# ScalarE's Softplus for the step width of a Mamba layer, and new orders of work

## What was changed

One Softplus of ScalarE, read from PSUM, writes `dt`. Abs, Exp, Tanh, the three Squares and the four VectorE products per half are gone, with their constants, signals and the polynomial on the host. A step `soft_set` runs a Softplus on one column into a spare tile. The orders of all four engines are new.

```diff
-                if step == "s":
-                    dve.wait_ge(s_spe.sem, s_spe.at(b, h + 1))
-                    dve.scalar_tensor_tensor(s.sp_e[:, h, :], s.sp_t[:, h, :], 1.0, s.sp_e[:, h, :],
-                                             ALU.add, ALU.mult).then_inc(s_sps.sem, 1)
-                if step == "dt":
-                    dve.wait_ge(s_spq.sem, s_spq.at(b, h + 1))
-                    link(dve, s.steps, dve.scalar_tensor_tensor(s.u[:, h, :], s.u[:, h, :], RESTS[1], s.sp_e[:, h, :],
-                                                                ALU.add, ALU.mult))
-                    link(dve, s.steps, dve.scalar_tensor_tensor(s.sp_t[:, h, :], s.sp_t[:, h, :], LEAD * RESTS[0],
-                                                                s.u[:, h, :], ALU.add, ALU.mult))
-                    dve.scalar_tensor_tensor(s.dt[:, h, :], bank[:, s.low + h, :], 0.0, s.sp_t[:, h, :],
-                                             ALU.max, ALU.add).then_inc(s_dt.sem, 1)
...
-                if step == "abs":
+                if step == "soft_set":
+                    act.wait_ge(s_pool_stages.sem, s_pool_stages.at("constants"))
+                    act.activation(spare_act[:, 2 * b + 1:2 * b + 2], minus_half[:, 0:1], ACT.Softplus)
+                if step == "soft":
                     act.wait_ge(s_dtp.sem, s_dtp.at(b, h + 1))
-                    act.activation(s.sp_abs[:, h, :], bank[:, s.low + h, :], ACT.Abs).then_inc(s_abs.sem, 1)
-                if step == "exp":
-                    act.wait_ge(s_abs.sem, s_abs.at(b, h + 1))
-                    act.wait_ge(s_pool_stages.sem, s_pool_stages.at("constants"))
-                    act.activation(s.sp_e[:, h, :], s.sp_abs[:, h, :], ACT.Exp, scale=-1.0)
-                    act.activation(s.sp_t[:, h, :], s.sp_abs[:, h, :], ACT.Tanh, bias=half_ln2[:, 0:1], scale=0.5) \
-                        .then_inc(s_spe.sem, 1)
-                if step == "s2":
-                    act.wait_ge(s_sps.sem, s_sps.at(b, h + 1))
-                    link(act, s.scalar_steps, act.activation(s.dt[:, h, :], s.sp_e[:, h, :], ACT.Square, scale=0.25))
-                    act.activation(s.u[:, h, :], s.dt[:, h, :], ACT.Square, bias=poly_bias[:, 1:2])
-                    act.activation(s.sp_t[:, h, :], s.dt[:, h, :], ACT.Square, bias=poly_bias[:, 0:1],
-                                   scale=LEAD ** 0.5).then_inc(s_spq.sem, 1)
+                    act.activation(s.dt[:, h, :], bank[:, s.low + h, :], ACT.Softplus).then_inc(s_dt.sem, 1)
```

More of the change, by code:

```diff
@@ L41 @@
 POOL_PLAN = """
[L42 to L47, removed]
+m0.rstd m1.rstd m0.pick m1.taps:0 m0.w:0 m1.taps:1 m0.w:1 m0.w:2 m0.w:3 m0.w:4 m0.w:5 m0.w:6 m0.w:7 m0.w:8 m0.w:9
+m0.w:10 m0.w:11 m0.w:12 m1.u:1 m0.w:13 m0.w:14 m0.w:15 m1.w:0 m1.w:1 m1.w:2 m1.w:3 m1.w:4 m1.w:5 m1.w:6 m1.w:7 m1.w:8
+a0.rstd m1.w:9 m1.w:10 m1.w:11 m1.w:12 a0.rstd_ln m1.w:13 m1.w:14 m1.w:15 a0.qk:2 a0.qk:3 a0.pv:0 a1.rstd a0.pv:2
+a0.pv:3 a1.qk:1 a1.qk:2 a0.rstd2 a1.rstd_ln a1.pv:1 a1.pv:2 a1.pv:3 a0.xx1 a0.share:2 a0.share:3 a0.share:6 l0.rstd
+a1.rstd2 a1.xx1 a1.share:0 l0.xb a1.share:3 a1.share:5 a1.share:7 l1.rstd l0.out_rstd c0.rstd c0.rstd_ln c0.qk:2
+c0.qk:3 l1.xb l1.out_rstd c0.pv:0 c1.rstd c1.rstd_ln c0.pv:1 c1.qk:2 c1.qk:3 c0.rstd2 c1.pv:0 c1.pv:1 c1.pv:3 c0.xx1
 c0.share:3 c0.share:5 c1.rstd2 c1.xx1 c1.share:0 c1.share:1 c1.share:3 c1.share:5 c1.share:6
@@ L50 @@
 VECTOR_PLAN = """
[L51 to L65, removed]
+m0.norm m0.taps m0.weights m1.norm m0.taps1 m0.xc:0 m0.xc:1 m0.rows m0.rows_low m0.bc m0.z:0 m0.z:1 m0.bc_low m0.u:0
@@ new lines @@
+m0.u:1 m0.bx:0 m0.scan:0 m0.bx:1 m0.scan:1 m1.xc:0 m0.bx:2 m0.scan:2 m0.scan:3 m0.scan:4 m0.bx:5 m0.scan:5 m1.xc:1
+m1.z:0 m0.scan:6 m0.scan:7 m0.bx:8 m0.scan:8 m0.scan:9 m1.z:1 m1.bc m0.scan:10 m1.u:0 m0.bx:11 m0.scan:11 m0.scan:12
+m0.scan:13 m0.bx:14 m0.scan:14 m1.bc_low m0.scan:15 m1.scan:0 m1.bx:1 m1.scan:1 m0.gate m1.scan:2 m1.scan:3 m1.bx:4
+m1.scan:4 m1.scan:5 m1.scan:6 m1.bx:7 m1.scan:7 m1.scan:8 a0.norm m1.scan:9 m1.bx:10 m1.scan:10 m1.scan:11 m1.scan:12
+m1.bx:13 m1.scan:13 m1.scan:14 m1.scan:15 a0.qk:0 a0.qk:1 m1.gate a0.score:0 a0.shift:0 a0.shift:1 a0.pv:1 a1.norm
@@ new lines @@
+a0.shift:2 a0.shift:3 a0.sum:1 a0.total a0.rec a0.sum:2 a1.qk:0 a1.qk:3 a0.o a1.score:1 a1.score:0 a0.norm2 a1.shift:0
+a1.shift:1 a1.pv:0 a0.logits a0.gate a1.shift:2 a1.score:3 a1.shift:3 a1.total a1.rec a0.gated:4 a1.sum:3 a1.o a0.y:0
+a0.y:1 l0.norm a1.norm2 a1.logits a1.gate a1.gated:1 a1.gated:2 l0.k l0.q a1.gated:3 l0.k_rstd a1.gated:7 l0.v a1.y:0
+a1.y:1 l0.kv l1.norm l0.out l0.xl c0.norm l1.k l1.k_rstd l1.q l1.v c0.qk:0 l1.kv c0.qk:1 c0.score:1 l1.out c0.shift:0
+c0.shift:1 l1.xl c1.norm c0.shift:2 c0.shift:3 c0.total c0.rec c0.pv:2 c0.pv:3 c0.sum:2 c1.qk:0 c0.o c1.qk:1
@@ L66 @@
+c1.score:1 c0.norm2 c1.shift:0 c1.shift:1 c0.logits c1.score:3 c0.gate c1.shift:2 c1.shift:3 c1.sum:0 c1.total c1.pv:2
+c1.rec c1.sum:2 c1.sum:3 c1.o c0.gated:7 c1.norm2 c0.y:0 c1.logits c1.gate c1.gated:0 c0.y:1 c1.gated:1 c1.gated:2
+c1.gated:3 c1.gated:4 c1.gated:6 c1.gated:7 c1.y:0 c1.y:1
 """
 SCALAR_PLAN = """
-m0.nrm m0.nT m0.z:0 m0.tap m0.rows_hi m1.nrm m0.conv:0 m1.nT m0.conv:1 m0.z:1 m1.tap:0 m0.dt_low m1.tap:1 m0.bc
-m0.abs:0 m0.abs:1 m0.bc_mid m1.conv:0 m0.exp:0 m0.exp:1 m0.s2:0 m0.s2:1 m0.rates m0.bt m1.conv:1 m0.rows_mid m0.gains
@@ L70 @@
[L70 to L83, removed]
+m0.nrm m0.nT m0.tap m0.rows_hi m0.conv:0 m1.nrm m0.conv:1 m1.nT m0.z:0 m0.z:1 m0.rates m0.rows_mid m0.dt_low m0.bc
@@ new lines @@
+m0.soft:0 m0.soft:1 m0.bc_mid m1.tap:0 m0.decay:0 m0.bt m1.tap:1 m0.decay:1 m0.decay:2 m0.ut:0 m1.conv:0 m0.decay:3
+m0.ut:1 m0.bu:3 m0.bu:4 m0.decay:4 m1.conv:1 m0.decay:5 m0.bu:6 m1.z:0 m0.bu:7 m0.decay:6 m0.decay:7 m0.bu:9 m1.bc
+m0.decay:8 m0.decay:9 m0.bu:10 m0.bu:12 m1.dt_low m1.z:1 m0.decay:10 m0.decay:11 m1.soft:0 m1.soft:1 m0.bu:13
+m0.decay:12 m1.bt m1.bc_mid m0.decay:13 m0.decay:14 m0.decay:15 m0.bu:15 m1.ut:0 m1.ut:1 m1.bu:0 m1.decay:0 m1.bu:2
+m1.decay:1 m1.bu:3 m1.decay:2 m1.bu:5 m1.decay:3 m1.bu:6 m0.yt:0 m0.yt:1 m0.gains m1.decay:4 m1.decay:5 m1.decay:6
@@ new lines @@
+m1.decay:7 m0.xa m1.bu:8 m1.bu:9 m1.decay:8 m1.decay:9 m1.bu:11 m1.bu:12 m1.decay:10 m1.decay:11 a0.scaled m1.bu:14
+m1.decay:12 m1.decay:13 a0.hT m1.bu:15 a0.q m1.decay:14 a0.lat m1.decay:15 a0.k a0.v a0.nrm a0.st:1 m1.yt:0 m1.yt:1
+a0.prob:0 m1.xa a0.prob:1 a0.st:2 a0.st:3 a0.prob:2 a1.scaled a0.prob:3 a1.hT a1.lat a1.q a1.k a0.rw a1.v a0.rt a0.x1
+a0.squares a0.x1T a1.prob:0 a1.prob:1 a1.st:2 a0.gate a1.prob:2 a0.gated:0 a0.gated:1 a0.gated:2 a1.prob:3 a1.nrm
+a0.gated:3 a1.rw a0.gated:5 a0.gated:6 a1.rt a0.gated:7 a1.x1 a1.squares a1.x1T l0.nrm l0.nT a1.gate a1.gated:0
@@ new lines @@
+l0.k_exp l0.q_exp l0.k_sq a1.gated:4 a1.gated:5 a1.gated:6 l0.kvo l1.nrm l1.nT l1.k_exp l1.q_exp c0.scaled l1.k_sq
+c0.hT c0.lat c0.q c0.k l1.kvo c0.v c0.st:0 c0.prob:0 c0.st:2 c0.st:3 c0.prob:1 c0.prob:2 c0.prob:3 c1.scaled c0.rw
+c1.hT c1.lat c1.q c1.k c0.rt c0.nrm c1.v c0.x1 c0.squares c1.st:0 c0.x1T c1.prob:0 c1.prob:1 c1.st:2 c0.gate
+c0.gated:0 c0.gated:1 c1.prob:2 c1.prob:3 c0.gated:2 c0.gated:3 c0.gated:4 c0.gated:5 c1.rw c1.nrm c0.gated:6 c1.rt
+c1.x1 c1.squares c1.x1T c1.gate m0.soft_set c1.gated:5 m1.soft_set
@@ L84 @@
 """
 TENSOR_PLAN = """
[L86 to L100, removed]
@@ L101 @@
-c0.share:1 c0.share:2 c1.sum:1 c1.rt c0.expert:5 c1.base1 c0.expert:6 c1.ot:0 c1.ot:2 c1.ot:3 c0.expert:7 c1.proj
-c0.share:4 c0.share:6 c1.x1turn c0.share:7 c1.logits c1.expert:0 c1.expert:1 c1.expert:2 c1.expert:3 c1.expert:4
+m0.turn m0.bias:0 m0.xi m0.conv:0 m0.z:0 m0.z:1 m1.turn m0.xp m0.dt:0 m0.dt:1 m1.xi:0 m0.bt m1.xi:1 m0.skip m0.b:0
+m0.ut:0 m0.b:1 m0.ut:1 m0.b:2 m0.y:0 m0.but:3 m0.but:4 m0.y:1 m1.z:0 m0.b:5 m0.y:2 m0.y:3 m0.but:6 m0.but:7 m1.xp
+m0.y:4 m0.y:5 m0.b:8 m1.z:1 m0.but:9 m0.y:6 m0.but:10 m0.y:7 m1.dt:0 m0.b:11 m0.y:8 m1.dt:1 m1.bt m0.but:12 m0.y:9
@@ new lines @@
+m0.y:10 m0.but:13 m0.b:14 m0.y:11 m0.y:12 m1.ut:0 m1.ut:1 m0.but:15 m0.y:13 m1.but:0 m0.y:14 m1.b:1 m1.skip m0.y:15
+m1.but:2 m1.but:3 m0.yt m1.y:0 m1.y:1 m1.b:4 m0.out m1.y:2 m1.but:5 m1.but:6 m1.b:7 m1.y:3 m1.y:4 m1.y:5 m1.but:8
+m1.but:9 m1.y:6 m1.y:7 m1.b:10 m1.y:8 m1.but:11 m1.but:12 m1.y:9 m1.y:10 m1.b:13 a0.turn a0.q m1.y:11 m1.but:14 a0.lat
+m1.but:15 a0.k m1.y:12 m1.y:13 m1.y:14 a0.v m1.y:15 a0.score:1 m1.yt a0.back:1 m1.out a0.score:2 a0.back:2 a0.score:3
+a0.sum:0 a0.back:3 a1.turn a1.q a1.lat a1.k a1.v a0.sum:3 a0.rt a0.ot:1 a0.ot:2 a0.base1 a0.proj a0.x1turn a0.expert:0
@@ new lines @@
+a0.expert:1 a0.logits a1.score:2 a0.expert:2 a1.back:2 a1.sum:0 a1.sum:1 a0.expert:3 a0.expert:4 a0.expert:5
+a0.share:0 a0.share:1 a0.share:4 a0.expert:6 a0.expert:7 a1.rt a1.sum:2 a1.ot:3 a1.base1 a1.proj a0.share:5 a0.share:7
+a1.x1turn a1.expert:0 a1.expert:1 a1.expert:2 a1.logits l0.turn l0.k l0.q a1.expert:3 a1.expert:4 a1.expert:5
+a1.share:1 a1.share:2 a1.expert:6 a1.expert:7 l0.v a1.share:4 a1.share:6 l0.kv l0.kvp l0.base l0.out l1.turn l1.k l1.q
```

(17 more changed lines are left out.)

## The computation

```python
x_dbl = jnp.einsum('bti,ei->bte', xc, x_proj_w)
dt_lo, Bp, Cp = jnp.split(x_dbl, [DT_RANK, DT_RANK + D_STATE], axis=-1)
dt = jax.nn.softplus(jnp.einsum('btr,ir->bti', dt_lo, dt_proj_w) + dt_proj_b)
A = -jnp.exp(A_log)
def step(h, inp):
    dt_t, B_t, C_t, x_t = inp
    dA = jnp.exp(dt_t[..., None] * A[None])
    dBx = dt_t[..., None] * B_t[:, None, :] * x_t[..., None]
    h = dA * h + dBx
    y_t = jnp.sum(h * C_t[:, None, :], axis=-1)
    return (h, y_t)
```

## The kernel as it stood

| what | value |
| --- | --- |
| median of 3 timed executions | 305.93 us (305.86 to 311.93) |
| span of the profiled execution, slowest core | 304.6 us (cores: 301.2 to 304.6) |
| VectorE busy | 248.0 us, 81% |
| TensorE busy, matmuls | 245.5 us, 81% |
| GpSimd busy | 212.2 us, 70% |
| ScalarE busy | 191.9 us, 63% |
| first scan starts, last scan ends | 41.10 us, 141.6 us |

### Profiler output for the unedited kernel

One profiled execution on the slowest core, in us unless ns is written; L12 is line 12 of the kernel. 1 busy time (PEld: TensorE's weight loads), 2 busy tenths in 40 slices (PEclk: granted clock), 3 DMA queues, 4 the chain that ended last, 5 costly groups with the idle time before them and its releaser, 6 DMA issues.

```text
span 304.6 us, 4498 instructions; the slowest of 8 cores (301.2 to 304.6 us)
## 1 busy us (share of the span) xinstructions
PE 245.5 (81%) x1559; PEld 192.1 (63%) x1559; DVE 248.0 (81%) x387; ACT 191.9 (63%) x447; POOL 212.2 (70%) x125
## 2 busy tenths in 40 slices
PE   8994488938697777776987899989777659989995
PEld 2441266728586566575986688778455547977792
DVE  5552899999999999999869988638567999999572
ACT  1579979999888879963264466377157144545710
POOL 2228125776978888989899999664341959999555
PEclk9987559797799999997799999999879999999998
DMA  5900503423334544360000000000000000000011
GB/s 134 258 18 5 139 2 58 78 71 71 84 92 94 87 83 85 84 92 1 0 2 0 0 3 0 2 0 0 3 0 0 0 0 2 3 1 0 2 36 34
DMA packets 8342, 12.39 MB, mean 41 GB/s; under 512 B 950, under 2 KB 3638, under 8 KB 8192
## 3 DMA queue, kind: packets, MB, share of 16 engines
q1 hardware_dynamic: 8320, 12.11, 18.1%
HBM read 11.52 MB, written 0.59 MB: 40 GB/s over the span
## 4 chain that ended last, share of the span: by engine, by line
PE 48%; DVE 23%; ACT 19%; issue 5%; POOL 3%; DVEq 0%; POOLq 0%; ACTq 0%
PE bank L1275 32%; PE bank L1279 11%; DVE hs L863 11%; ACT b_u L1159 5%; ACT d_a L1141 4%; POOL weighed L667 2%; ACT q_arena L1049 2%; PE bank L1283 2%; DVE bank L850 2%; DVE bank L954 2%; PE bank L1407 1%; DVE q_arena L964 1%; ACT q_arena L1206 1%; DVE q_stats L753 1%; DVE q_peak L963 1%
## 5 line engine op out<-in xcount | busy, mean ns | idle before, releaser
L667 POOL TENSOR_TENSOR weighed<-hs,c_sb 128x1024 f32<-128x1024 f32 x32 | 77.1, 2419 | 31.9 <-DVE hs L863 24.7
L863 DVE TENSOR_TENSOR_SCAN hs<-d_a,bank 128x1024 f32<-128x1024 f32 x32 | 72.2, 2278 | 1.7 <-POOL weighed L667 1.2
L1275 PEld LDWEIGHTS bank<-late,q_arena 128*128 128x128 f32 x388 | 47.6, 195 | 8.7 <-issue 3.4
L1275 PE MATMUL bank<-late,q_arena 128*128 128x128 f32 (+1 forms) x388 | 49.5, 279 | 2.2 <-ACT q_arena L1251 1.9
L1141 ACT ACTIVATE d_a<-q_arena,middle 128x511 f32<-128x511 f32 x64 | 41.7, 710 | 7.0 <-DVE hs L863 7.0
L1279 PE MATMUL bank<-early,weighed 128*128 128x128 f32 x256 | 36.5, 293 | 6.9 <-POOL weighed L667 6.9
L1279 PEld LDWEIGHTS bank<-early,weighed 128*128 128x128 f32 x256 | 31.6, 151 | 11.0 <-POOL weighed L667 9.3
L1279 PE MATMUL bank<-early,q_arena 128*128 128x128 f32 x288 | 34.8, 276 | 2.9 <-DVE q_arena L964 2.9
L1279 PEld LDWEIGHTS bank<-early,q_arena 128*128 128x128 f32 x288 | 32.7, 143 | 4.9 <-issue 4.9
L1159 ACT ACTIVATE b_u<-q_arena 128x256 f32<-128x256 f32 x80 | 33.5, 495 | 0.7 <-PE bank L1407 0.7
L1407 PE MATMUL bank<-early,b_u 128*128 128x128 f32 x160 | 24.0, 301 | 8.6 <-DVE bank L850 5.2
(11 more groups left out here) (178 smaller groups left out, 451.3 us busy)
## 6 DMA issues: line engine op xcount, KB each, us to landing
c_sb<-c_rows SPq DMA_DIRECT2D x32, 256.0 KB, 4.3
late<-in_late SPq DMA_DIRECT2D x1, 1061.0 KB
q_xin<-in_x SPq DMA_DIRECT2D x2, 256.0 KB, 5.6
out<-q_xa SPq DMA_DIRECT2D x4, 128.0 KB, 1.8
rows<-in_rows SPq DMA_DIRECT2D x1, 336.0 KB, 9.3
early<-in_early SPq DMA_DIRECT2D x1, 325.0 KB, 3.8
middle<-in_middle SPq DMA_DIRECT2D x1, 273.0 KB, 6.7
conv_in_w<-in_conv_w SPq DMA_DIRECT2D x1, 256.0 KB, 5.9
```

The costliest lines, as they stand in the source:

```text
L667: pool.tensor_tensor(weighed[:, k % 2, :, :], hs[:, k % 2, :, :], c_sb[:, k % C_SLOTS, None, :].broadcast_to([P, HALVES, TOK]), ALU.mult) \
L863: dve.tensor_tensor_scan(hs[:, k % 2, :, :].rearrange("p h t -> p (h t)"), d_a[:, k % 2, :, :].rearrange("p h t -> p (h t)"), input_of(g). ...
L1275: return pe.matmul(out, lhsT, rhs, start=start, stop=stop)
```

## Forecast, written ahead of the run

VectorE was taken to bound the scans, a chain of waits the start before them. From 305.9 us, 10 us at the head and 6.3 us in the scans came off and 2 us of waits were added: 292 us, range 287 to 299.5.

## Timing with the edit

Slower: a run takes 0.76% more time than it did.

The kernel after takes 308.6 us, the median of 7 executions, against 305.9 us before: the ratio is 1.0076, with a 95% interval of 1.0053 to 1.0100. It is slower by 0.8%, where 292 us was forecast.

A forecast was written before the change was run, and what follows sets the result against it.

The forecast's parts named there:

- The later layers shift as they are.: Layers behind the last scan: their new orders were taken to shift unchanged, with 0 us in the sum.
- rival: No gain: ScalarE limits the first scans, later layers' new orders cost a few microseconds; 302 us; within 2% 0.08.
- The head: Stretch ahead of the first scan: it was to start at about 31 us instead of 41.10 us, 10 us won.
- the time from the projection to the products u: Ahead of the scans: eleven microseconds were to shrink to two Softplus of about 0.7 us each.
- The new places of the steps ahead of the projection: Ahead of the scans: earlier conv:1 and xp, and m1.xi behind dt, bring the projection 2 to 3 us forward.
- the first decay: Ahead of the first scan: an Exp table load of 1.28 us and m1.tap:0 (1.8 us and more) stand before it.
- The scans: First to last scan: VectorE bounds it and loses 6.3 us of work, with 2 us set against that; 4.3 us shorter.
- The products that leave VectorE there: In the scans: two products of 0.84 and six of 0.69 us for sequence 1 go, 5.8 us.
- The 2 us set aside for this: In the scans: allowance for VectorE waiting early on for ScalarE and GpSimd, 2 us.
- The table loads: Ahead of and in the scans: loads of 1.28 us, one perhaps hidden while ScalarE waits, a second Exp load early on.
- The outcomes without a gain over 2%: Whole kernel: within 2% was given a chance of 0.08, slower 0.02.

## Afterwards

### Why the prediction was wrong

**The main cause.** The change is two changes. The Softplus alone, in the orders of before, makes a core's span 6.7 us shorter (302.6 to 295.9 us). The new orders give back more: those of the Mamba steps 3.3 us (299.2 us with them and the later layers in their old order), those of the three later layers another 5.2 us (304.4 us for the change as made). The new order of the later layers put on the old kernel alone costs 10.3 us (312.9 us), so its price depends on what stands around it. The net is +1.8 us in the spans and +0.8% in the time. Against the forecast, the later layers came out 7.2 us longer, the scans 4.7 us and the stretch ahead of them 2.9 us: 14.8 of the 16.6 us between 292 and 308.6 us.

**The step that failed: "The later layers shift as they are."** The prediction read the new orders of these layers as a few neighbouring steps changing places and gave them 0 us in the sum, and "a few microseconds" only in its rival. From the last scan to the end the kernel took 161.5 us before and 168.7 us after. Of ScalarE's 108 steps in these layers 66 stand at another place in their sequence, of TensorE's 140 steps 68. In the traces the loss shows in two stretches: in the first attention-and-experts layer, from the softmax reciprocal of the second sequence to the first sequence's result (7.2 us before, 10.5 us after, with VectorE waiting 3.05 us for TensorE), and between the softmax reciprocals of the two sequences in the last layer (24.9 us before, 28.7 us after). Every kernel with the new order of these layers has both losses, and none with the old order has either. Moving back the two TensorE steps, or the one GpSimd step, that stood behind these waits brought nothing: 10.7 us or more and 32.7 us. So the order as a whole is shown as the cause; which of its moves start the loss is not. For the first stretch the traces point to ScalarE: its last gated product of the first sequence there, which TensorE adds to the sum of the experts, ends 0.7 us ahead of that reciprocal before and 6.2 us behind it after. No run tested that, nor one engine's order alone.

**The head: 10 us forecast, 7.1 us measured.** That the time from the projection to the products u would shrink to little more than two Softplus was right: from the projection's end to u it took 11.1 us before and 2.2 us after, and a Softplus takes 0.60 us. Two terms were sized wrongly. The new places of the steps ahead of the projection were to bring it 2 to 3 us forward and brought 1.4 us (26.1 to 24.7 us). And the first decay, behind a tap of 2.5 us (forecast at 1.8 us and more), a load of 1.28 us and its own 1.34 us, was done at 31.7 us only, later than the 31 us at which the first scan was to start. Missed was what the new TensorE order puts in between: the first product of u and B waited 1.0 to 4.3 us for the broadcast of B, queued behind the second sequence's input projection and 16 matmuls that the first sequence's output needs only later. Without it the first scan could have started at 31.7 us, as the first decay ended; it started at 33.3 us. (Times are medians of the eight cores.)

**The scans: 4.3 us shorter forecast, 0.4 us longer measured.** The products that leave VectorE there, 5.8 us, were read rightly, but its busy time fell by 3.4 us only: rows_low went out too (1.2 us), but both products xc of sequence 1 came in (1.3 us, where one had been counted), and a product u took 2.17 us in place of 0.87 us. And even the work that was saved didn't shorten the stretch: the forecast took VectorE as the only limit because it hardly waited. Now it waited, on the slowest core for ScalarE's decays and b_u (5.7 us) and on another core for GpSimd's product by C too (2.7 us), and its idle time rose from 3.0 to 8.6 us on the slowest cores. The 2 us set aside for this were too few. Even with the orders left as they were and only the Softplus put in, the scans took 98.7 us against 101.0 us: 2.3 us for 5.8 us of work. With the Mamba steps in their new order as well (and the later layers in the old one) they took 103.5 us, so that order lengthens the scans by 4.8 us, more than the 3.7 us by which it starts them earlier. ScalarE, 87.1 of 100.5 us busy before, was close behind VectorE; that it is the next limit is read from the waits and from no run of its own.

**The table loads: right in kind.** Softplus brought four loads of 1.28 us ahead of and in the scans. With Relu, which needs none of them, in the place of Softplus, the span was 1.6 us shorter. The Trainium skill, page "ScalarE: Activation LUTs", section "What ACT_TABLE_LOAD costs", states 1283 ns for a load, and the rows show 1283 ns. It adds a drain of about 1380 ns; in this trace the load began 0.02 us after the instruction before it ended, and the Softplus started as the load ended (25.27 + 1.28 us, start at 26.56 us), so no such time stands on either side here, and the measurement decides. A fifth load, in the step soft_set near the end, fell into ScalarE's idle time (at 291.6 us on core 7), as foreseen.

**The rival had half of the mechanism.** The way to no gain that the prediction named had two parts. That the new orders of the later layers cost is what happened, with 7.2 us behind the last scan and not "a few". That ScalarE would hand back most of the earlier start happened otherwise: the start stayed 7.1 us earlier, and it was the cut in VectorE's work that the waits in the scans used up. The time came to 308.6 us and not to 302 us. The outcomes without a gain over 2% had been given 10% in all; a change that rewrites the orders of all engines deserved far more.

### What to carry to other kernels

When a change comes with new orders, price it as two changes, and run the small one in the old orders first: here the small one took 2.2% off a core's span, and the whole change made the kernel 0.8% slower. An engine that never waits tells that it is a limit, not that it is the only one; before counting its saved work as time, look at the busy share of the next engine in the same stretch (here 87 of 100 us). Where every engine runs a fixed list of steps, moving the step at which a wait is seen need not cure it: both single moves tried here only passed the wait on. Look first at what that step itself waits for, on the other engines.

### What the runs showed of the hardware

A small VectorE instruction can be held up until a GpSimd instruction beside it ends. The kernel after, around l1.xl, slowest core:

```profile
243.89 4.09 POOL L557 TENSOR_TENSOR q_arena<-q_arena 128x2048 f32<-128x2048 f32 x1 [0.20 <-ACT q_arena L1186]
244.07 1.12 DVE L892 SCALAR_TENSOR_TENSOR q_arena<-bank,q_mv,spread 128x128 f32<-128x128 f32 x4
245.22 3.69 DVE L897 SCALAR_TENSOR_TENSOR q_xin<-q_arena,q_rstd 128x128 f32<-128x128 f32 x4
```

Beside the same GpSimd product, the four instructions with an operand in PSUM (L892) took 1.12 us, as they did without it; the first of the four with both tiles in SBUF (L897) took 2.91 us and ended at 248.1 us, when the product had ended at 247.98 us. With c1.rstd moved ahead of the product, so that nothing ran on GpSimd at that time, it took 0.35 us. The product u, of two tiles in SBUF, took 2.17 us in place of 0.69 us in the same way: it started at 69.57 us beside a product by C that ended at 71.19 us, and ended at 71.74 us. The Trainium skill, page "SBUF — State Buffer", section "SBUF: two separate sides", states that a VectorE instruction with two SBUF inputs and a GpSimd instruction that reads SBUF take a shared port pair as an exclusive lock for the whole instruction: the one that starts first gets it, and "the other fully blocks". The trace agrees: here GpSimd started first, and VectorE's instruction ended 0.15 us after GpSimd's.
